# Three buffers instead of two for loaded ternary weights, and a new order of calls, in a four-part transformer block on 8 cores

### What is the reference?

```python
# x: (16, 256, 256) float32; each part has its own layer norm and a residual
x = x + recurrent(layernorm(x))   # sigmoid gates, h = a * h + x along the sequence
x = x + lut_ffn(layernorm(x))     # weights lut[idx] (16 entries), 688 hidden, silu(gate) * up
x = x + attention(layernorm(x))   # softmax over the 256 x 256 features, 4 projections
x = x + ternary_ffn(layernorm(x)) # below

def ternary_quant(w_fp32, g=64):
    w = w_fp32.astype(jnp.bfloat16)
    w_g = w.reshape(-1, g)
    scale = jnp.clip(jnp.mean(jnp.abs(w_g), axis=-1, keepdims=True), 1e-08, None)
    q = jnp.clip(jnp.round(w_g / scale), -1, 1)
    w_hat = (q * scale).reshape(w.shape)
    return w + jax.lax.stop_gradient(w_hat - w)

def ternary_ffn(x):               # w_gate_up (2048, 256), w_proj (256, 1024)
    gate, up = jnp.split(einsum('bsd,hd->bsh', x, ternary_quant(w_gate_up)), 2, axis=-1)
    return einsum('bsh,dh->bsd', rms_norm(silu(gate) * up), ternary_quant(w_proj))
```

### Which lines change?

The loaded tiles get a third buffer: the load of tile q waits for `ternary_add(q - 3)`, and tiles 0 to 2 wait for no ternary call. `q_a` keeps two buffers, so `ternary_abs(q)` now waits for `ternary_add(q - 2)` itself. Every engine's list of calls is put in a new order; no call is added or removed. The diff shows the definitions, most of GpSimd's list, and the later half of the other lists; the earlier half is reordered as well.

```diff
 QN = QGU + NT * D // QC
+QR = 3
 LN_EPS = 1e-5
...
-        q_b = [sb(f"q_b{i}", [P, QC], BF16) for i in range(2)]
+        q_b = [sb(f"q_b{i}", [P, QC], BF16) for i in range(QR)]
         q_a = [sb(f"q_a{i}", [P, QC], BF16) for i in range(2)]
         q_s = [sb(f"q_s{i}", [P, QC], BF16) for i in range(2)]
...
-        x_in, q_in = per_seq("x_in"), [sem(f"q_in{i}") for i in range(2)]
+        x_in, q_in = per_seq("x_in"), [sem(f"q_in{i}") for i in range(QR)]
...
             def load_ternary(q):
-                i = q % 2
+                i = q % QR
                 if q == 0:
                     pool.wait_ge(idx_in[IR - 1], 16)
-                if q >= 2:
-                    pool.wait_ge(q_add, q - 1)
+                if q >= QR:
+                    pool.wait_ge(q_add, q - QR + 1)
                 if q < QGU:
                     src = w_gu[q // 2 * P:(q // 2 + 1) * P, q % 2 * QC:(q % 2 + 1) * QC]
                     dst = q_b[i][:]
...
@@ GpSimd's calls, up to ln_shift(3, 1)
+            spread_rows()
             identity()
-            first_step()
             head_mask()
-            spread_rows()
             gate_blocks()
             ln_pow(1, 0)
             ln_shift(1, 0)
             load_ternary(0)
-            load_ternary(1)
             ln_pow(1, 1)
             ln_shift(1, 1)
+            load_ternary(1)
+            load_ternary(2)
+            first_step()
             ln_pow(2, 0)
             ln_shift(2, 0)
             ln_pow(2, 1)
             ln_shift(2, 1)
-            load_ternary(2)
+            load_ternary(3)
             ln_pow(3, 0)
             ln_shift(3, 0)
-            load_ternary(3)
+            load_ternary(4)
+            load_ternary(5)
             ln_pow(3, 1)
             ln_shift(3, 1)
...
 
             def ternary_abs(q):
-                i = q % 2
-                s.activation(q_a[i][:], q_b[i][:], ACT.Abs)._wait_ge(q_in[i], 16 * (q // 2 + 1)).then_inc(q_abs, 1)
+                if q >= 2:
+                    act.wait_ge(q_add, q - 1)
+                s.activation(q_a[q % 2][:], q_b[q % QR][:], ACT.Abs)._wait_ge(q_in[q % QR], 16 * (q // QR + 1)).then_inc(q_abs, 1)
 
             def ternary_mean(q, j):
...
@@ ScalarE, the calls from f_silu(0, 1) to t_silu(1, 0)
             f_high(5, 0)
             f_silu(0, 1)
+            f_silu(1, 1)
             f_high(0, 1)
-            f_silu(1, 1)
+            f_high(1, 1)
+            ternary_abs(2)
+            f_silu(2, 1)
             ternary_out(0)
-            f_high(1, 1)
-            f_silu(2, 1)
             f_silu(3, 1)
             f_high(2, 1)
+            ternary_mean(2, 0)
+            f_high(3, 1)
             f_silu(4, 1)
-            ternary_abs(2)
             ln_norm_odd(3, 0)
-            f_high(3, 1)
-            f_high(4, 1)
-            ternary_mean(2, 0)
+            ternary_mean(2, 1)
             ln_copy(3, 0)
             f_silu(5, 1)
-            ternary_mean(2, 1)
-            ternary_out(1)
+            f_high(4, 1)
             f_high(5, 1)
             qk_even(0)
             ternary_abs(3)
+            ternary_out(1)
+            ternary_mean(3, 0)
+            ternary_abs(4)
             s_exp(0, 0)
             s_exp(0, 1)
-            ternary_mean(3, 0)
+            ternary_mean(3, 1)
+            ternary_mean(4, 0)
+            v_copy(0)
             ln_norm_odd(3, 1)
-            ternary_mean(3, 1)
-            v_copy(0)
             pb_copy(0)
+            ternary_mean(4, 1)
             ln_copy(3, 1)
             ternary_out(2)
-            ternary_abs(4)
-            ternary_mean(4, 0)
             qk_even(1)
-            ternary_mean(4, 1)
-            ln_norm_odd(4, 0)
+            ternary_abs(5)
             ternary_out(3)
-            ln_copy(4, 0)
+            ternary_mean(5, 0)
             s_exp(1, 0)
             s_exp(1, 1)
+            ln_norm_odd(4, 0)
+            ln_copy(4, 0)
+            v_copy(1)
+            pb_copy(1)
             t_silu(0, 0)
-            v_copy(1)
+            ternary_out(4)
+            t_silu(1, 0)
+            t_square(0, 0)
             t_high(0, 0)
...
@@ VectorE, the calls from f_mult(0, 1) to ternary_add(5)
             f_mult(0, 1)
             ternary_sub(0)
+            f_mult(1, 1)
             ternary_add(0)
             add_to_x(2, 0)
-            f_mult(1, 1)
+            ternary_cut(1)
             ln_stats(3, 0)
+            ln_stats(3, 1)
+            f_mult(2, 1)
             f_low(0, 1)
+            ternary_sign(1)
             ln_mean(3, 0)
-            f_mult(2, 1)
+            ln_mean(3, 1)
+            f_mult(3, 1)
+            ln_var(3, 0)
+            ternary_signed(1)
             f_low(1, 1)
-            ln_stats(3, 1)
-            ternary_clamp(1)
-            ln_mean(3, 1)
-            ln_var(3, 0)
-            ternary_cut(1)
-            f_mult(3, 1)
             f_low(2, 1)
-            ternary_sign(1)
+            ternary_hat(1)
             ln_norm_even(3, 0)
+            ternary_sub(1)
+            f_low(3, 1)
+            ternary_clamp(2)
+            ternary_add(1)
+            ternary_cut(2)
             f_mult(4, 1)
-            ternary_signed(1)
-            f_low(3, 1)
+            ternary_sign(2)
+            f_mult(5, 1)
+            ternary_signed(2)
             f_low(4, 1)
-            ternary_hat(1)
-            ternary_sub(1)
-            ternary_add(1)
-            f_mult(5, 1)
-            ternary_clamp(2)
-            ternary_cut(2)
...
             ln_mean(3, 3)
-            s_bias(0)
             ln_var(3, 1)
-            ternary_sub(2)
             s_recip(0)
             p_norm(0, 0)
             p_norm(0, 1)
-            ternary_add(2)
+            ln_norm_even(3, 1)
             ternary_clamp(3)
-            ln_norm_even(3, 1)
             ternary_cut(3)
             ternary_sign(3)
             ternary_signed(3)
             ternary_hat(3)
+            ternary_clamp(4)
             add_to_x(3, 0)
+            ternary_sub(3)
             ln_stats(4, 0)
+            ln_stats(4, 1)
+            ternary_add(3)
             ln_mean(4, 0)
-            ln_stats(4, 1)
             ln_mean(4, 1)
+            qk_odd(1)
+            ternary_cut(4)
             ln_var(4, 0)
-            ternary_sub(3)
-            ternary_add(3)
-            ln_norm_even(4, 0)
...
+            ternary_sign(4)
+            ternary_signed(4)
             s_max(1)
             s_bias(1)
-            ln_low(4, 0)
+            ln_norm_even(4, 0)
             s_recip(1)
             p_norm(1, 0)
             p_norm(1, 1)
-            ternary_sign(4)
-            ternary_signed(4)
-            t_mult(0, 0)
+            ln_low(4, 0)
             ternary_hat(4)
-            t_low(0, 0)
             ternary_sub(4)
             ternary_add(4)
-            t_mult(1, 0)
+            t_mult(0, 0)
...
             t_mult(4, 0)
-            ln_low(4, 1)
-            t_low(2, 0)
+            t_low(3, 0)
             ternary_clamp(5)
+            t_low(4, 0)
+            t_mult(0, 1)
             ternary_cut(5)
-            t_mult(0, 1)
...
             ternary_hat(5)
-            t_mult(3, 1)
-            t_mult(6, 0)
-            ternary_sub(5)
             t_low(2, 1)
             t_mult(4, 1)
             t_low(5, 0)
+            ternary_sub(5)
+            ternary_add(5)
+            t_variance(0)
+            t_mult(5, 1)
+            t_low(6, 0)
             t_low(3, 1)
-            t_mult(7, 0)
-            ternary_add(5)
...
@@ TensorE, the calls from f_up(2, 1) on
             f_up(2, 1)
             f_up(3, 1)
             f_up(4, 1)
+            ternary_sum(2, 0)
+            f_up(5, 1)
             f_down(0, 1)
-            f_up(5, 1)
+            ternary_sum(2, 1)
             f_down(1, 1)
-            ternary_sum(2, 0)
             ln_turn(3, 0)
             ln_turn(3, 1)
             f_down(2, 1)
             f_down(3, 1)
-            ternary_sum(2, 1)
             qk_product(0)
             qk_product(1)
             f_down(4, 1)
+            ternary_sum(3, 0)
             f_down(5, 1)
             scores(0)
-            ternary_sum(3, 0)
+            ternary_sum(3, 1)
             values(0)
-            ternary_sum(3, 1)
+            ternary_sum(4, 0)
             weighted(0)
             ln_turn(3, 2)
             ln_turn(3, 3)
+            ternary_sum(4, 1)
             attended(0)
             qk_product(2)
-            ternary_sum(4, 0)
             qk_product(3)
+            ternary_sum(5, 0)
+            scores(1)
+            values(1)
             ln_turn(4, 0)
-            ternary_sum(4, 1)
-            scores(1)
             ln_turn(4, 1)
-            values(1)
+            weighted(1)
             t_up(0, 0)
-            weighted(1)
+            attended(1)
             t_up(1, 0)
-            attended(1)
             t_up(2, 0)
-            ternary_sum(5, 0)
             t_up(3, 0)
             t_down(0, 0)
-            ternary_sum(5, 1)
             t_up(4, 0)
             ln_turn(4, 2)
             t_down(1, 0)
```

(231 more changed lines are left out.)

65 lines of the change are left out of this document (22 added, 43 removed).

### Where does the old version spend its time?

The page is one execution under the profiler, slowest core; times in us unless marked ns, Lnnn a source line. Parts: engine busy times, 40 slices in busy tenths (PEclk is TensorE's granted clock), DMA queues, the critical chain, the costliest instruction groups (busy, mean ns, idle before and its releaser), DMA issues.

```text
span 126.2 us, 2765 instructions; the slowest of 8 cores (124.1 to 126.2 us)
## 1 busy us (share of the span) xinstructions
PE 116.8 (93%) x1014; PEld 86.4 (68%) x1014; DVE 108.6 (86%) x267; ACT 79.6 (63%) x164; POOL 31.3 (25%) x59
## 2 busy tenths in 40 slices
PE   4999997999999999999999997968999999969990
PEld 1334462555576894999995685724889999959980
DVE  2899999999999999699989987795697769996952
ACT  4100599999996263527487288646788896867520
POOL 6703604002100003001311014033000560493630
PEclk9999999999999999999999999999999999999999
DMA  2999999835000000000600400611500000000004
GB/s 48 224 322 257 284 274 168 245 114 166 8 0 0 5 0 0 5 0 3 83 0 0 83 5 0 66 17 10 76 0 0 5 0 0 0 3 5 0 20 146
DMA packets 5293, 8.34 MB, mean 66 GB/s; under 512 B 544, under 2 KB 3616, under 8 KB 5280
## 3 DMA queue, kind: packets, MB, share of 16 engines
q1 hardware_dynamic: 3648, 6.59, 17.4%
q0 software_dynamic: 1632, 1.57, 9.6%
HBM read 9.21 MB, written 0.52 MB: 77 GB/s over the span
## 4 chain that ended last, share of the span: by engine, by line
PE 45%; DVE 28%; DMA 13%; ACT 6%; issue 5%; POOL 1%; DVEq 0%; POOLq 0%
PE bank L1154 27%; PE bank L1191 12%; DMA q_b<-w_gu 7%; DVE mask L790 6%; DMA q_b<-w_pr 4%; ACT q_a L483 2%; DVE th_lo L885 2%; DVE q_a L858 2%; DVE q_a L854 2%; PE bank L1171 2%; DVE q_c L862 2%; PE bank L1244 2%; DVE f_sh L882 2%; PE bank L1313 1%; DMA gate_s<-gate_small 1%
## 5 line engine op out<-in xcount | busy, mean ns | idle before, releaser
L790 DVE TENSOR_SCALAR mask<-idx,entry 128x2048 bf16<-128x2048 int16 (+1 forms) x36 | 24.5, 710 | 0.0
L1191 PE MATMUL bank<-mask,table 128*32 128x512 bf16 (+1 forms) x432 | 24.2, 368 | 0.0
L368 POOL TENSOR_TENSOR ln_rs<-ln_ve,minus_half 128x2 f32<-128x2 f32 x8 | 8.4, 1050 | 60.9 <-DVE ln_ve L770 60.9
L1191 PEld LDWEIGHTS bank<-mask,table 128*32 128x32 bf16 x432 | 10.5, 96 | 11.1 <-issue 1.8
L1154 PE MATMUL bank<-n_hi,tw 128*128 128x256 f32 x64 | 16.8, 299 | 0.0
L1154 PE MATMUL bank<-n_lo,tw 128*128 128x256 f32 x64 | 15.7, 282 | 0.0
L1154 PE MATMUL bank<-n_hi,fw_hi 128*128 128x256 f32 x44 | 12.9, 294 | 0.0
L1154 PE MATMUL bank<-n_hi,fw_lo 128*128 128x256 f32 x44 | 12.4, 283 | 0.0
L1154 PE MATMUL bank<-n_lo,fw_hi 128*128 128x256 f32 x44 | 12.4, 282 | 0.0
L1154 PEld LDWEIGHTS bank<-n_hi,tw 128*128 128x128 f32 x64 | 12.1, 190 | 0.3
L1154 PEld LDWEIGHTS bank<-n_lo,tw 128*128 128x128 f32 x64 | 12.2, 190 | 0.1
(11 more groups left out here) (133 smaller groups left out, 294.9 us busy)
## 6 DMA issues: line engine op xcount, KB each, us to landing
idx<-gu_idx SPq DMA_DIRECT2D x4, 512.0 KB, 8.1
idx<-dn_idx SPq DMA_DIRECT2D x3, 512.0 KB, 4.5
q_b<-w_gu POOLq DMA_DIRECT2D x4, 256.0 KB, 6.9
idx<-gr_idx SPq DMA_DIRECT2D x2, 384.0 KB, 5.9
xr<-L_attn_x SPq DMA_DIRECT2D x2, 256.0 KB, 7.9
q_b<-w_pr POOLq DMA_DIRECT2D x2, 256.0 KB, 5.0
out<-xr SPq DMA_DIRECT2D x4, 128.0 KB, 1.7
qkw<-L_attn_Wq SPq DMA_DIRECT2D x1, 256.0 KB, 4.4
```

The lines of the kernel that those rows point to most:

```text
L368: g.tensor_tensor(rs[k][:, tiles(b)], ve[k][:, tiles(b)], minus_half[:], ALU.pow)._wait_ge(ln_ve[k], b + 1).then_inc(ln_rs[k], 1)
L790: ins = v.tensor_scalar(mask[n % MR][:, :, 0:w], idx[l % IR][:, 0:4 * w].rearrange("p (j w) -> p j w", w=w), entry[:, e:e + 1], None, ALU. ...
L1191: last = mm(lookup_bank(l)[j * QUAD:(j + 1) * QUAD, :], table[:, e, k, :], mask[n % MR][:, j, 0:w], start=(e, k) == (0, 0), stop=(e, k) == ...
```

### What were the times without the change?

| what | before |
|---|---|
| time, median of 3 runs | 128.65 us (127.81 to 128.76) |
| profiled execution | 127.85 us, span 126.2 us on the slowest core (124.1 to 126.2 us) |
| TensorE matmul busy | 116.8 us, 93% |
| VectorE busy | 108.6 us, 86% |
| ScalarE busy | 79.6 us, 63% |
| GpSimd busy | 31.3 us, 25% |
| granted TensorE clock | 0.99 to 1.00 on all cores |
| chain that ended last | TensorE 45%, VectorE 28%, DMA 13%, ScalarE 6%, issue 5% |
| of it, ternary loads | `q_b<-w_gu` 7%, `q_b<-w_pr` 4% |

### What happened to the run time?

The edit cost 1.0% of the run time.

| what | before | after |
|---|---|---|
| time, median of 15 runs each | 128.13 us | 129.44 us (128.91 to 130.02) |
| ratio after to before, 95% interval | | 1.0102 (1.0077 to 1.0126) |
| profiled execution, spans of the cores | 124.1 to 126.2 us | 125.4 to 127.7 us |
| TensorE matmul busy | 116.8 us | 116.9 us |
| VectorE busy | 108.6 us | 108.4 us |

What follows compares the result with a forecast made beforehand. TensorE was taken to bound most of the kernel, with three ternary loads on the later chain; 1.3 plus 0.6 us of its idle time, about 1.9 us, took 128.65 to about 126.7 us, range 124.9 to 128.8 us.

Steps and rivals of the forecast that it cites:

- The step that failed: Lookup and first feed-forward stages: TensorE shows no idle time from 10 to 20 us, so a new order only shifts work.
- the sum: TensorE idle time after 58 us: 1.3 of 2.4 us plus 0.6 of the 1.1 us at the end, about 1.9 us.
- The strongest way to the other side: Tile 2's load delays index tiles, new lists wait from 70 to 120 us: about 130.7 us; slower by over 1% 0.12.
- The loads' part of the prediction: From about 58 us, three ternary loads of 4.76, 4.10 and 5.12 us leave the chain; gain about 1.9 us.

### Why was the prediction wrong?

The prediction was 126.7 us, 1.5% faster, with a range of 124.9 to 128.8 us. The changed kernel takes 129.44 us against 128.13 us, ratio 1.0102 (1.0077 to 1.0126).

**The main cause of the outcome: VectorE's new list calls the first norm's variance one mask sooner but not the norm itself, and that holds a tiny GpSimd instruction for 1.8 us at 13 us.** The diff printed above leaves out this part of VectorE's list:

```diff
             ln_mean(1, 0)
+            softplus(8)
+            ln_mean(1, 1)
             masks(0, 3)
-            ln_mean(1, 1)
+            ln_var(1, 0)
             masks(1, 0)
-            ln_var(1, 0)
             masks(1, 1)
             masks(1, 2)
             ln_norm_even(1, 0)
             masks(1, 3)
             masks(2, 0)
-            softplus(8)
```

A mask compares 128 x 2048 indices with an entry and takes VectorE 0.7 us; three of them instead of two now stand between the variance (`ln_var`) and VectorE's half of the norm (`ln_norm_even`). The GpSimd instruction, which needs the variance and computes the layer norm's shift of one value a partition, takes 2.22 us in the changed kernel and 0.40 us before, on every core. With the norm call put one mask sooner, and nothing else, the changed kernel is 0.6% faster than the kernel before (ratio 0.9936, 0.9904 to 0.9967): the one place is worth 1.0102 - 0.9936 = 1.7% of the time. The opposite move in the kernel before, with two buffers and the old lists, lengthens it to 1.56 us and costs 0.54% (0.24 to 0.84%).

**The mechanism is a hold by VectorE.** Where three masks come ahead of the norm, the shift begins under the third and is let in only 0.04 to 0.05 us behind the last instruction of the unbroken run of masks and norm: it takes 2.22 us with two masks behind the norm, 1.56 us with one, 0.90 us with a subtraction that reads PSUM right behind it. The Trainium skill, page "SBUF — State Buffer", section "SBUF: two separate sides", says that VectorE and GpSimd share a pair of ports under an exclusive lock: of a VectorE instruction in a two-port mode, or with two inputs in SBUF, and a GpSimd instruction, the one that starts first has the pair for its whole instruction and the other is blocked. The traces agree in that the shift ends 0.04 to 0.05 us behind VectorE's run, and they go further: the hold lasts over up to four VectorE instructions in a row (the third mask, the norm, two masks). No run here shows in which mode the masks and the norm ran, so that the lock is what holds the shift is argued; that these instructions of VectorE hold it is shown.

**About half of the 1.7% goes with TensorE's order and its clock.** The new list of TensorE put the transposes that need this norm ahead of one lookup that could have filled part of the wait, and the gates behind them ahead of another. On the slowest core TensorE was busy 0.43 us from 14 to 16 us, and on some cores (one to six of eight in each run) its granted clock then fell to 0.50, 1.2 GHz: the eight gate products took 3.1 to 3.6 us there instead of 2.0. With these two lookups put ahead again, and the shift still at 2.22 us, no core loses the clock there and the ratio is 1.0019 (0.9990 to 1.0047). So of the 1.7%, about 0.8% (1.0102 - 1.0019) goes with TensorE's order and the clock, and 0.8% (1.0019 - 0.9936) with the held shift itself; each ratio is known to about 0.3%. Filling the wait alone bought little: the lookups then end at 50.4 to 51.0 us, on the cores of the changed kernel that kept the clock at 50.4 to 51.4 us. The Trainium skill, page "TensorE: Matmul & The Clock Gate", Part 1, says that a gate passes half or all of the pulses by how busy TensorE has been of late; the rows with 0.50 behind the gap agree.

**The step that failed: that the first 50 us could not change.** The prediction reasoned that TensorE has no idle time in the lookup stage, so that a new order of the same calls could only shift work there, and let the sum begin at 58 us. It read this off the stretch from 10 to 20 us alone. At 21 us TensorE of the kernel before waited 0.88 to 1.31 us on every core for VectorE's half of the norm of the second sequence; on its slowest core:

```profile
21.12 0.44 PE L1171 MATMUL bank<-ident,xn 128*128 128x128 f32 x2 [0.88 <-DVE xn L776]
```

So the stage hung on the norms already, and the new lists moved the wait to the norm of the first sequence and made it 1.57 us on most cores, with the clock behind it. By the point in TensorE's list ahead of which both kernels have made the same calls (the start of `f_down(1, 0)`), the changed kernel is at 52.1 to 54.3 us, the kernel before at 51.0 to 51.4 us. On the slowest cores that is 3.0 us lost where the prediction counted nothing, against 1.5 us won behind it. A stage in which TensorE is full is kept full by its list; a list in which the next call depends on a norm leaves it empty. The order of VectorE's masks about the first norm was not looked at together with the GpSimd instruction that runs beside them.

**The strongest way to the other side was a wrong one.** It was that tile 2's load would delay the index tiles, and that the new lists would wait in new places from 70 to 120 us. In the changed kernel VectorE waits for index data 0.3 us in all in the first 30 us, ahead of the first mask, before any ternary load is issued; and with the norm one mask sooner, or with a subtraction right behind it, the changed kernel keeps tile 2's early load and is 0.6% or 0.8% faster than the kernel before. A new wait behind 70 us is there (0.59 us from 90 to 100 us), but on the slowest core TensorE's idle time from 70 to 120 us falls from 3.47 to 2.97 us.

**The loads' part of the prediction held in kind and was sized too high.** That the three loads of ternary weights would leave the chain of work that ended last is so: they are 0% of it, 11% before. But 1.9 us was counted as the gain. The early lists of the kernel before (up to about 50 us), followed by the later lists of the change and its three buffers, give 0.75% (0.45 to 1.04%), about 1.0 us; the buffer alone, in the old lists, 0.48% (0.24 to 0.72%), 0.6 us. The prediction's sum took TensorE's idle time from the slowest core, 3.5 us from 70 to 90 and 110 to 120 us. On the cores whose loads landed soon, the same stretch from 80 to 90 us held 0.2 us of it before, not 1.3, and in the changed kernel most of the idle time is still there (1.66 + 0.72 us, and 0.59 us that is new from 90 to 100 us). The buffer, with the lists that go with it, takes away the spread between cores: from the start of `f_down(1, 0)` to the end they took 73.1 to 74.9 us before and 73.3 to 73.4 us after, all alike. As the slowest core sets the time, that is worth the slow cores' excess, and not the loads' length; the cores that had been fast won nothing.

### What carries over to other kernels?

When a diff reorders every engine's list, read the new lists around each short instruction that a full engine depends on, above all one on GpSimd next to an unbroken run of VectorE instructions such as these masks, also in the stages where the busiest engine shows no idle time. Keep independent work on TensorE ahead of anything that waits for such an instruction, since a gap can cost a second time through the clock. Size the gain of taking a wait away by the spread of all cores, not by the waits of the slowest one. When stages of two kernels are compared, choose a mark ahead of which both lists have made the same calls.

### What did the runs show of the hardware that was not expected?

A GpSimd instruction of 0.40 us (128 values) was held for 2.22, 1.56 and 0.90 us, by what followed on VectorE. The hold ended, with no pause of VectorE, at the first instruction behind the run of masks and norm that was neither: the statistics of the next tile (2.22 us), a tensor_scalar of 128 x 2 values (1.56 us), a subtraction that reads PSUM (0.90 us). In the kernel before it began under the norm itself, behind a pause of VectorE, and ended 0.05 us behind the norm although a mask was next; what lets it in there and not behind the norm of the other kernels is not settled. TensorE's clock fell to half behind a gap in which it was busy 0.43 of 2 us, on some cores and not on others that had the same gap (two cores were busy 0.43 of the same 2 us and show a clock of 1.00 behind it). In the kernel before, TensorE was busy 0.70 to 1.12 of the 2 us from 20 to 22 us, and all eight cores show 1.00 up to 120 us.
